# The decay as three bf16 terms, the second half's raw scores earlier, and other places for minima, copies and sums

**Profiler page.** How to read it: one execution, slowest core, us unless ns; L and a number is a source line. 1 busy time by engine, 2 the same in 40 slices (tenths; PEclk the granted TensorE clock), 3 DMA queues, 4 the chain that set the end, 5 groups by cost and what they waited for, 6 DMA issues and landing times.

```text
span 109.0 us, 2596 instructions; the slowest of 8 cores (102.9 to 109.0 us)
## 1 busy us (share of the span) xinstructions
PE 89.5 (82%) x1046; PEld 54.1 (50%) x1046; DVE 65.7 (60%) x173; ACT 53.8 (49%) x117; POOL 26.6 (24%) x59
## 2 busy tenths in 40 slices
PE   4988996998999891646998798979878699979791
PEld 1435542335356670213665455645556487735390
DVE  5624799924830777897858979797791001175621
ACT  4032199000536337316568879796887911213540
POOL 5489995010000153950303010110101000020000
PEclk9999999999999999855579999999999855555558
DMA  2999107799999400000000000000000000000000
GB/s 65 160 275 297 55 35 266 173 176 220 210 225 245 181 0 0 3 0 0 0 6 3 6 0 0 6 0 6 0 6 0 0 6 0 0 0 0 0 3 24
DMA packets 3292, 7.22 MB, mean 66 GB/s; under 512 B 464, under 2 KB 1488, under 8 KB 3280
## 3 DMA queue, kind: packets, MB, share of 16 engines
q1 hardware_dynamic: 3136, 7.05, 26.1%
q10 hardware_dynamic: 144, 0.01, 0.1%
HBM read 5.76 MB, written 1.30 MB: 65 GB/s over the span
## 4 chain that ended last, share of the span: by engine, by line
PE 66%; ACT 14%; DVE 11%; issue 5%; POOL 1%; DVEq 0%; ACTq 0%
PE p_sc L808 11%; PE p_y L848 10%; ACT probs L1060 7%; PE p_mx L531 4%; PE p_mx L609 4%; DVE set_max L1233 3%; PE p_mx L788 3%; PE p_mx L848 3%; PE p_mx L858 3%; ACT k_part L966 2%; PE p_sc L928 2%; PE p_sc L592 2%; PE p_sc L609 2%; PE p_mx L551 2%; PE p_mx L910 2%
## 5 line engine op out<-in xcount | busy, mean ns | idle before, releaser
L1233 DVE TENSOR_REDUCE set_max<-p_mx 128x2 f32<-128x802 f32 x32 | 30.7, 990 | 6.3 <-PE p_mx L788 6.3
L1060 ACT ACTIVATE probs<-p_sc 128x512 f32<-128x512 f32 x48 | 26.1, 597 | 4.0 <-PE p_sc L808 3.4
L808 PE MATMUL p_sc<-Qm,Kx 64*128 64x128 bf16 (+1 forms) x208 | 14.2, 233 | 6.4 <-ACT probs L1060 5.2
L808 PEld LDWEIGHTS p_sc<-Qm,Kx 64*128 64x128 bf16 (+1 forms) x208 | 7.8, 100 | 14.1 <-ACT probs L1060 7.3
L788 PE MATMUL p_mx<-Kx,Qx 64*128 64x401 bf16 x64 | 12.7, 374 | 2.1 <-DVE set_max L1233 1.6
L848 PE MATMUL p_y<-probs,Vx 128*32 128x128 f32 (+1 forms) x392 | 13.7, 280 | 0.0
L848 PEld LDWEIGHTS p_y<-probs,Vx 128*32 128x32 f32 (+1 forms) x392 | 10.4, 114 | 3.1 <-issue 1.7
L513 POOL CAST q_terms<-xmax 128x2 bf16<-128x2 f32 x8 | 1.5, 192 | 30.4 <-DVE xmax L1239 30.4
L478 POOL TENSOR_TENSOR Vx<-vx_raw,rowb 128x512 f32<-128x512 f32 (+1 forms) x4 | 4.2, 1082 | 17.4 <-ACT vx_raw L973 14.7
L531 PE MATMUL p_mx<-warm 128*128 128x512 bf16 x16 | 5.5, 495 | 1.4 <-DVE warm L1125 1.4
L1165 DVE CUSTOM_DVE_ANT_0 raw<-p_sc,penalty 128x256 f32<-128x256 f32 x12 | 4.4, 420 | 3.3 <-PE p_sc L592 3.3
(11 more groups left out here) (234 smaller groups left out, 161.2 us busy)
## 6 DMA issues: line engine op xcount, KB each, us to landing
Kx<-scr_k SPq DMA_DIRECT2D x6, 400.2 KB, 9.4
scr_k<-k_part SPq DMA_DIRECT2D x3, 400.2 KB, 3.4
w<-in_w_all SPq DMA_DIRECT2D x1, 960.0 KB, 11.5
ctx_sb<-in_ctxT SPq DMA_DIRECT2D x1, 512.0 KB, 7.4
mask<-in_masks SPq DMA_DIRECT2D x1, 358.0 KB, 5.5
rowb<-in_row_bias SPq DMA_DIRECT2D x1, 324.0 KB, 8.1
ctx_sb<-in_ctxT SPq DMA_DIRECT2D x1, 288.5 KB, 7.6
w<-in_w_all SPq DMA_DIRECT2D x1, 196.0 KB, 7.9
```

What stands on the lines that cost most here:

```text
L808: return pe.matmul(sc_bank(unit(n, s))[0:keys, c0:c0 + OWN], Kx[rows, p, c * P:c * P + keys], Qm[rows, p, :], start=True, stop=True)
L1060: nc.scalar.activation(probs[0:rows, e + s, 0:width], sc_bank(unit(n, s))[0:rows, 0:width], ACT.Exp).then_inc(bank_done, 1)
L1233: nc.vector.tensor_reduce(set_max[:, p % 2, :, u:u + 1], p_mx[:, 2 * (idx % 2):2 * (idx % 2) + 2, 0:PIECE], AX.X, ALU.max).then_inc(set_ta ...
```

**Timings so far.**

| | before |
|---|---|
| median of 3 runs | 111.58 us (110.89 to 111.68) |
| the profiled execution | 110.74 us, its span 109.0 us |
| spans of the 8 cores | 103.2, 104.7, 103.9, 104.8, 109.0, 104.5, 102.9, 105.8 us |
| mean granted clock of TensorE | 0.859 on the slowest core, 0.919 to 0.950 on the others |
| busy share, slowest core | TensorE 82%, VectorE 60%, ScalarE 49%, GpSimd 24% |
| 70 to 80 us, busy | TensorE 8.44, VectorE 8.38, ScalarE 8.41 us of 10 |
| 40 to 44 us, TensorE busy | 1.53 us of 4 |

**Task.**

```python
# self attention, 16 heads of 8; FF sums head 0's positive scores over earlier rows
S = relu(att[:, 0]), with column 0 and the diagonal set to 0
FF = cumsum(S shifted down by one row)
att = att - FF                         # causal; of each row the 50 keys of least FF stay
x = x + (softmax(att) @ v) @ w_proj.T + b_proj
# cross attention over 1601 context rows, 16 heads
x = x + softmax(q @ k.T / sqrt(8)) @ v @ Wo.T + bo
# 8 routed experts of which the best 2 count, and 2 shared ones
x = x + mixture(layernorm(x))
```

**Change tried.**

- The decay is split by GpSimd into three bf16 terms whose sum is the decay, and each float32 matmul with it becomes three bf16 ones.
- The second half's raw scores of the first two banks move ahead of the last decay product, and the other two ahead of the drop masks.
- VectorE splits both halves' minima (GpSimd had the first), and copies the sums of self attention and of the cross attention's first two parts out of PSUM (ScalarE did). GpSimd adds the first group of values later.
- In the cross attention the sums of a pair's steps 0 and 1, which followed step 2's scores, and of steps 2 and 3, which followed the next step 0's, now follow step 2 (step 0), the next step 0 (step 1) and the next step 1 (steps 2 and 3). The fold of the second part's sums stands behind the last scores.
- Matmuls whose result nobody reads (`keep_warm`) are added: 5 ahead of the stacked queries, 2 ahead of each of four sets, and 2 and 6 near the end.

```diff
                                     group_mask.unsqueeze(2).to_broadcast([P, GROUP_HEADS, OWN]),
                                     ALU.mult).then_inc(heads_ready, 1)
+            pool.wait_ge(nff_ready, 1)
+            nc.gpsimd.tensor_copy(decay[:, 0], nff[:, 0:T]).then_inc(decay_step, 1)
+            pool.wait_ge(decay_step, 1)
+            nc.gpsimd.tensor_tensor(decay_left[:], nff[:, 0:T], decay[:, 0], ALU.subtract).then_inc(decay_step, 1)
+            pool.wait_ge(decay_step, 2)
+            nc.gpsimd.tensor_copy(decay[:, 1], decay_left[:]).then_inc(decay_step, 1)
+            pool.wait_ge(decay_step, 3)
...
-            for n in range(1, len(VGROUPS)):
+            for n in range(len(VGROUPS)):
                 add_values(n)
             pool.wait_ge(wo_ready, 1)
             for i in range(2):
...
             def less_decay(bank, t, start):
-                spread = [neg_ident[:].unsqueeze(1).to_broadcast([P, 4, OWN]),
-                          neg_ident[:, OWN - BLOCK:OWN].unsqueeze(1).to_broadcast([P, 8, BLOCK])][t]
-                pe.matmul(bank, nff[:, t * P:(t + 1) * P], spread, start=start, stop=True, skip_group_check=True)
+                spread = [neg_ident_bf[:].unsqueeze(1).to_broadcast([P, 4, OWN]),
+                          neg_ident_bf[:, OWN - BLOCK:OWN].unsqueeze(1).to_broadcast([P, 8, BLOCK])][t]
+                for part in range(3):
+                    pe.matmul(bank, decay[:, part, t * P:(t + 1) * P], spread, start=(start and part == 0), stop=True,
+                              skip_group_check=True)
...
             late_scores((3,), True).then_inc(tiles_made, 1)
+            raw_scores(1, range(0, 2))
             less_decay(late_bank[1], 1, False)
-            pe.wait_ge(tiles_made, 1)
-            early_scores(0, (1, 3), False)
-            late_scores((0, 2), False)
-            pe.wait_ge(drop_ready, 1)
-            for bank in neg_bank[0]:
-                add_drop(bank, 0)
-            for bank in late_bank:
-                add_drop(bank, 1)
-            raw_scores(1, range(0, 2))
             def turn_minima(half):
                 pe.wait_ge(smin_split, half + 1)
...
             turn_minima(0)
+            pe.wait_ge(tiles_made, 1)
+            early_scores(0, (1, 3), False)
+            late_scores((0, 2), False).then_inc(tiles_made, 1)
             pe.wait_ge(smin_kept, 1)
             raw_scores(1, range(2, 4))
+            pe.wait_ge(drop_ready, 1)
+            for bank in neg_bank[0]:
+                add_drop(bank, 0)
+            for bank in late_bank:
+                add_drop(bank, 1)
+            pe.wait_ge(tiles_made, 2)
             ready_scores(0)
             pe.wait_ge(smin_ready, 12)
             early_scores(1, (0, 2), True).then_inc(tiles_made, 1)
+            turn_minima(1)
             for bank in neg_bank[1]:
                 less_decay(bank, 0, False)
-            pe.wait_ge(tiles_made, 2)
-            early_scores(1, (1, 3), False)
+            pe.wait_ge(tiles_made, 3)
+            early_scores(1, (1, 3), False).then_inc(tiles_made, 1)
             for bank in neg_bank[1]:
                 add_drop(bank, 0)
-            turn_minima(1)
+            pe.wait_ge(tiles_made, 4)
             pe.wait_ge(sexp_ready, 3)
+            ready_scores(1)
             pe.wait_ge(vs_ready, 1)
             self_sums(0)
-            ready_scores(1)
             self_sums(1)
             turn_sums(0)
             turn_sums(1)
             pe.wait_ge(sexp_ready, 5)
             self_sums(2)
-            cross_values(0, slice(0, 1))
             pe.wait_ge(sexp_ready, 6)
             self_sums(3)
-            cross_values(0, slice(1, 2))
+            cross_values(0, slice(0, 1))
             turn_sums(2)
             turn_sums(3).then_inc(ys_turned, 1)
-            cross_values(0, slice(2, 4))
+            cross_values(0, slice(1, 4))
             def turn_rows(k, width):
...
             cross_values(3)
+            keep_warm(p_mx[:, 0], 5)
...
                 pe.wait_ge(fold_step, 1 + PARITY)
+                pe.wait_ge(set_taken, NP * SETS)
                 pe.wait_ge(yT_kept, part + 1)
...
-            for idx in range(1, SETS_AHEAD):
+            max_set(1)
+            pe.wait_ge(vx_kept, len(VGROUPS))
+            for idx in range(2, SETS_AHEAD):
+                keep_warm(p_s0, 2)
                 max_set(idx)
-            pe.wait_ge(vx_kept, len(VGROUPS))
             max_rows(0)
             for n in range(len(PLAN)):
                 p, i = divmod(n, STEPS)
-                if n == 2:
-                    pe.wait_ge(vx_ready, len(VGROUPS))
                 scores(n)
                 if n + SETS_AHEAD < NP * SETS:
                     max_set(n + SETS_AHEAD)
-                if i == 2:
+                if n == 2:
+                    pe.wait_ge(vx_ready, len(VGROUPS))
+                if i == 0 and p:
+                    sums(n - 3)
+                elif i == 1 and p:
+                    sums(n - 3)
                     sums(n - 2)
-                    sums(n - 1)
-                elif i == 0 and p:
+                elif i == 2:
                     sums(n - 2)
-                    sums(n - 1)
-                if p == LAST and i == FOLD_STEP:
+                if n == STEPS * LAST:
                     fold_sums(0)
-                    fold_sums(1)
-                if p == LAST and i == TURN_STEP:
-                    sums(n - 1)
-                    turn_rows("x", EARLY_C)
-                    sums(n)
-                    pe.wait_ge(wo_ready, 2)
-                    pe.wait_ge(ycT_kept["x"], 1)
-                    pe.matmul(p_early[:, 0:C], ycT["x"][0:EARLY_C, :], w[0:EARLY_C, W_XO:W_XO + C], start=True, stop=True)
-                    pe.matmul(p_early[:, C:2 * C], ycT["x"][0:EARLY_C, :], wo_c[0:EARLY_C, :], start=True,
-                              stop=True).then_inc(proj_made["x"], 1)
-
+            fold_sums(1)
+            sums(len(PLAN) - 3)
+            sums(len(PLAN) - 2)
+            turn_rows("x", EARLY_C)
+            sums(len(PLAN) - 1)
+            pe.wait_ge(wo_ready, 2)
+            pe.wait_ge(ycT_kept["x"], 1)
+            pe.matmul(p_early[:, 0:C], ycT["x"][0:EARLY_C, :], w[0:EARLY_C, W_XO:W_XO + C], start=True, stop=True)
+            pe.matmul(p_early[:, C:2 * C], ycT["x"][0:EARLY_C, :], wo_c[0:EARLY_C, :], start=True,
+                      stop=True).then_inc(proj_made["x"], 1)
             pe.wait_ge(late_ready, 5)
             pe.wait_ge(yT_kept, 3)
             pe.matmul(p_s0[:, 0:2 * C + 2], yT[:, LAST, :], w_late_c[:], start=True, stop=True).then_inc(z_made, 1)
             pe.matmul(p_s1[:, 0:2 * C], yT[:, LAST, :], w_late[:], start=True, stop=True).then_inc(z_made, 1)
+            keep_warm(p_mx[:, 3], 2)
             pe.wait_ge(experts_in, 16)
             pe.wait_ge(x2c_ready, 1)
...
             order = BLOCK_ORDER
...
-
-                    pe.wait_ge(x2_early_ready, 1)
-                    pe.wait_ge(x2_step, 3)
                 pe.transpose(hT_bank[order[i]][:, 0:OWN], hid[:, order[i], :], ident[:]).then_inc(hT_made, 1)
             def second_layer(i):
...
                 nc.scalar.activation(probs_out, scores, ACT.Exp, scale=-1.0).then_inc(sexp_ready, 1)
-            def keep_self_sums(quad):
-                act.wait_ge(ys_made, quad + 1)
-                nc.scalar.activation(ysT[:, quad, :], ys_bank[quad][:, 0:OWN], ACT.Copy).then_inc(ys_kept, 1)
-
-            keep_minima(0)
-            for n in range(3):
-                self_exps(0, n)
-            keep_minima(1)
-            keep_self_sums(0)
-            self_exps(1, 0)
-            self_exps(1, 1)
-            keep_self_sums(1)
-            self_exps(1, 2)
-            keep_self_sums(2)
-            keep_self_sums(3)
+            for half in range(2):
+                keep_minima(half)
+                for n in range(3):
+                    self_exps(half, n)
             act.wait_ge(ycT_made["s"], 1)
...
                     nc.scalar.activation(probs[0:rows, e:e + 2, 0:width], p_sc[0:rows, u:u + 2, 0:width],
                                          ACT.Exp).then_inc(bank_done, 1)
-                if i == 0 and p in (Y_PARTS[1][0], LAST):
-                    keep_sums(y_part(p) - 1)
             act.wait_ge(ycT_made["x"], 1)
             nc.scalar.activation(ycT["x"][0:EARLY_C, :], p_y[0:EARLY_C, 0:OWN], ACT.Copy).then_inc(ycT_kept["x"], 1)
-            keep_sums(2)
+            act.wait_ge(summed, len(PLAN))
+            nc.scalar.activation(yT[:, LAST], y_bank[2][:, 0:OWN], ACT.Copy).then_inc(yT_kept, 1)
             act.wait_ge(x2cT_made, 1)
...
+            def split_minima(half):
+
+                lows = smin[:, half * (H // 2):(half + 1) * (H // 2)]
+                dve.wait_ge(smin_ready, (half + 1) * (H // 2))
+                nc.vector.tensor_copy(smin_terms[:, half, :, 0], lows).then_inc(smin_step, 1)
+                dve.wait_ge(smin_step, half + 1)
+                nc.vector.tensor_tensor(smin_terms[:, half, :, 1], lows, smin_terms[:, half, :, 0],
```

(58 more changed lines are left out.)

**Effect.** New time over old: 0.904, so faster.

| | before | after |
|---|---|---|
| median | 111.62 us (110.89 to 111.68, 4 runs) | 100.61 us (100.3 to 109.75, 4 runs) |
| profiled execution | 110.74 us, span 109.0 us | 100.73 us, span 98.9 us |
| TensorE busy | 89.5 us | 86.0 us |
| stretch of the slowest core at half clock | 45.5 to 55.8 us and 86.5 to 107.0 us | 49.7 to 56.5 us |

The ratio of the times is 0.904 (95% interval 0.889 to 0.919). The run of 109.75 us had the four cores of one die at a mean clock of 0.80 to 0.84 and is set aside; without it the median is 100.5 us.

What follows compares the result with a forecast made beforehand. TensorE's instruction order was taken as the path up to 43 us and through the cross-attention pairs, VectorE's for the first four maxima. 111.6 - 1.4 - 0.7 - 1.4 - 1.5 = 106.6 us, 8 times in 10 between 101.8 and 110.2 us.

Steps and rivals of the forecast that it cites:

- some core still loses the clock near the end: From 90 to 95 us: the likeliest case was that a core still runs at clock 0.50; no gain counted.
- The fall's price: Near the end: the slowest core, at clock 0.50 from 90 to 95 us, ends 5 to 6 us behind others.
- The decay matmuls: First part: eighteen bf16 products at 4.4 us replace six float32 ones at 5.78 us, 1.4 us less.
- GpSimd's four operations: First part: the added operations should end near 16 us, before the products begin at 18.64 us.
- The earlier raw scores and minima: Second half, with copies on VectorE: they start earlier, 0.7 us less at the end of self attention.
- The pairs: Cross attention: sums fill TensorE's 0.61 us wait behind an exponential, 0.2 us for each of seven pairs, 1.4 us.
- The early clock: From 46 to 52 us at clock 0.50: holding it saves about 2 us; half credit, rounded up, 1.5 us.
- The way to the other side: Cross-attention pairs: held buffers and maxima delayed some 0.3 us a pair, no clock gain: about 113 us.

Runs made afterwards that it cites:

- the reordered pairs alone: Kernel before with only the cross-attention sums in their new places, fold behind the last scores, copies of the first two parts' sums on VectorE: 107.96 us median.
- the front part alone: Kernel before with only the decay in three bf16 terms, raw scores earlier, minima and self sums on VectorE, first values added later: 109.1 us.

**Why the prediction was wrong.**

The direction was right, the size was not: 106.6 us was forecast with 101.8 to 110.2 us around it, and the kernel took 100.61 us.

**Main cause of the measured outcome.** The largest share of the 11.0 us is that no core loses TensorE's clock at 84 to 87 us any more. Before, TensorE stood 0.96 us in the last pair behind ScalarE's exponentials, and in most runs some cores dropped there from 2.4 to 1.2 GHz and kept it for 20.5 us on the profiled core, nearly to the end. Filling that one stand in the kernel before, with four matmuls that start nothing earlier, gave 106.6 us, 5.0 us less. The rest goes in steps, in this order: with the reordered pairs alone the one run without a late fall took 103.3 us (3.3 us less, from a single run); with the front part as well and no added matmuls 100.95 us (2.4 us); with the added matmuls 100.61 us (0.3 us). How often cores fell: 33 of 112 before, 3 of 32 with the pairs alone, 18 of 32 with the front part alone, none of 32 with both or with the stand filled. That the stand causes the falls is shown for the kernel before. That its absence explains the changed kernel is likely, but of the 3 falls with the pairs alone the profiled one came without it.

**The step that failed** is the sentence that some core still loses the clock near the end. It took the late fall as given, while the trace had the stand behind which it came, and the change removes that stand: sums fill it, and a copy that held ScalarE's chain for 0.6 us (84.82 to 85.42 us, with its issue time) leaves that engine. The fall's price, put at 5 to 6 us between cores, had the right size, 6.45 us on the slowest core and 5.0 us in the time; it should have been in the sum. With 5.0 us for it the sum is 101.6 us, just under the stated range.

**The decay matmuls**, three bf16 products for each float32 one, were put at 1.4 us less; their pieces on the chain went from 5.78 to 4.25 us, 1.5 us less. GpSimd's four operations end at 15.6 us, ahead of the products, as estimated.

**The earlier raw scores and minima** were put at 0.7 us. The whole front was 2.83 us shorter up to the split queries, so they and the moved centring and copies brought about 1.3 us together, which no run divides. Of the 2.83 us, 0.6 us was lost again ahead of the first rows of maxima, where GpSimd had a fourth group of values to add, which I had not counted: TensorE waited 1.06 us for it.

**The pairs**, whose sums moved into TensorE's wait behind an exponential, were put at 0.2 us each, as a share of a wait of 0.61 us. That was ScalarE's piece of the chain; TensorE was idle for 0.53 us. A pair went from 4.65 to 4.23 us, 0.42 us, and with the new end of the loop this part was worth 3.3 us. Because ScalarE and VectorE were 84% busy I had counted a third of a wait that the sums filled for the most part. On the slowest core the stretch over the pairs became only 1.68 us shorter, as its early half clock now lay later, over the pairs, and TensorE waited 0.8 us for a copy.

**The early clock**, which the added matmuls were to keep, was put at 1.5 us. They move the fall from 45.5 to 49.7 us on the slowest core and bring 0.3 us in all. Put into the kernel before alone they had kept the clock on seven cores of eight, and the one run with no late fall took 104.67 us, 1.9 us less than with the stand filled. There TensorE waits 0.39 us for GpSimd just behind them; after the change it waits 1.06 us, seven cores of eight still fall at 48 to 51 us, and the slowest core sets the time. That this longer wait makes the difference was not tested alone. Core 0, which did not fall, ends at 96.7 us, 2.2 us ahead of the slowest.

**The way to the other side** (postponed sums holding buffers, VectorE's copies delaying maxima) showed once: one wait of 0.8 us on the first copy, at 70 us.

The Trainium skill, "TensorE: Matmul & The Clock Gate", Part 1, says that the gate has two settings, half and full rate, chosen by how busy the array has been. The late fall agrees: the rows have 1.00 ahead of it and 0.50 behind it, and it goes when the stand is filled. The section "HAM oscillation" of this page of the Trainium skill explains falls by waits of several microseconds between dense stretches; here stands of about 1 us within a dense stretch did it, and the measurement decides.

**What to carry to other kernels.**

On eight cores the time is that of the unluckiest one, so compare the clock of all cores and look at what TensorE stood for ahead of the slowest core's fall: filling a stand of 0.96 us was worth 5.0 us although nothing behind it started earlier. Where TensorE waits for an exponential in every step, put sums of an earlier step there rather than behind the wait, even if the other engines look nearly as busy. Matmuls that only keep the clock pay where the stand is that costs it. Those added at other places brought 0.3 us in the changed kernel, though 1.9 us in one run of the kernel before, so measure them again after every other change.

**What the runs showed of the hardware.**

- The same program falls on some cores and not on others: with the stand of 0.96 us, 33 of 112 cores ended above 107 us, and all others at 102.8 to 105.7 us. Once fallen, that kernel's slowest core stayed at 1.2 GHz for 20.5 us (86.5 to 107.0 us), though TensorE was busy in 7.9 of the 8 us from 88 to 96 us. With the pairs reordered alone a core was back at full clock after 10.5 us (86.5 to 97.0 us).
- The clock can fall in a nearly full stretch. With the pairs reordered alone, 3 cores of 32 fell late; the profiled one had been idle 0.4 us in the 4 us before. Why those, and why none with the shorter front as well (0 of 32), is not settled.
- The length of one stand does not decide alone. One of 0.96 us was followed by falls on some cores only; one of 0.61 us in the last pair was followed by none in 40 cores, and one of 0.8 us at 70 us by none on the eight profiled cores of the changed kernel.
